# Cross-attention without softmax on eight cores: context chunks 4 to 7 issued on signals, first chunk rounded by halves

## The edit

Signals for the loads, halves for the first chunk, the last wait.

SyncE issues z 4 once VectorE has split chunk 1, z 5 once TensorE has finished chunk 0, z 6 and 7 once it has finished chunk 1, and everything behind them once it has finished chunk 2. ScalarE and VectorE each round two of the first chunk's four blocks, where ScalarE had one and VectorE three. There are seven warm-up matmuls where there were eight. The root of the variance goes ahead of the rounding of chunk 5. The wait for the stores at the end moves from SyncE to GpSimd, and the block ends with GpSimd's drain, which it had left out.

```diff
-    WARM_UP = 8
+    WARM_UP = 7
...
-        block = ctx.enter_context(nc.Block(no_gpsimd_drain=True))
+        block = ctx.enter_context(nc.Block())
...
             for n in range(NB):
+                if n == 4:
+                    sp.wait_ge(z_split, 2)
+                elif n == 5:
+                    sp.wait_ge(chunk_done, 1)
+                elif n == 6:
+                    sp.wait_ge(chunk_done, 2)
                 sp.dma_start(ZT[:, n, :], ctxT[n * P:(n + 1) * P, :]).then_inc(z_loaded[n], 16)
                 if n == 3:
                     sp.dma_start(cols[:, :], columns).then_inc(params_loaded, 16)
+            sp.wait_ge(chunk_done, 3)
             load_weights(THETA_W, theta_wT)
...
-            sp.wait_ge(out_stored, 16 * len(OUT_TILES))
...
+            pool.wait_ge(out_stored, 16 * len(OUT_TILES))
...
-                nc.scalar.copy(Z_high[:, 0, 0:1, 0:P], z_blocks(0)[:, 0:1, :])._wait_ge(z_loaded[0], 16).then_inc(z_first_rounded, 1)
+                nc.scalar.copy(Z_high[:, 0, 0:HB, 0:P], z_blocks(0)[:, 0:HB, :])._wait_ge(z_loaded[0], 16).then_inc(z_first_rounded, 1)
...
-            for n in range(1, 6):
+            for n in range(1, 5):
                 round_z(n)
             root_variance()
+            round_z(5)
             round_z(6)
...
-                nc.vector.tensor_copy(Z_high[:, 0, 1:CB, 0:P], z_blocks(0)[:, 1:CB, :])._wait_ge(z_loaded[0], 16).then_inc(z_first_rounded, 1)
+                nc.vector.tensor_copy(Z_high[:, 0, HB:CB, 0:P], z_blocks(0)[:, HB:CB, :])._wait_ge(z_loaded[0], 16).then_inc(z_first_rounded, 1)
...
                 if n == NB - 1:
                     mm.then_inc(s_filled, 1)
+                elif n < BY_CHUNK and i == CB - 1:
+                    mm.then_inc(chunk_done, 1)
```

More of the change, by code:

```diff
@@ L143, in xattn @@
         z_rounded, z_split, x_rounded, x_split = sem("z_rounded"), sem("z_split"), sem("x_rounded"), sem("x_split")
-        z_doubled, z_first_rounded = sem("z_doubled"), sem("z_first_rounded")
+        z_doubled, z_first_rounded, chunk_done = sem("z_doubled"), sem("z_first_rounded"), sem("chunk_done")
         w_rounded, w_split = sem("w_rounded"), sem("w_split")
```

## The computation

```python
# per batch item: x, x_2 are (C=512, N=1024); CI = 256
g_x     = (g_w @ x_2 + g_b).T
theta_x = (theta_w @ x + theta_b).T
phi_x   = phi_w @ x_2 + phi_b
W  = theta_x @ phi_x / N
y  = (W @ g_x).T
wy = w_w @ y + w_b
out = bn_gamma * (wy - bn_mean) / sqrt(bn_var + 1e-5) + bn_beta + x
```

## Where the time went without the edit

| what | before |
|---|---|
| time, median of 2 runs | 59.06 us (58.28 to 59.85) |
| profiled execution: time, and span of its slowest core | 58.57 us, 57.0 us |
| granted TensorE clock, core 0 | 1.000 |
| TensorE matmul busy | 52.6 us, 92% |
| VectorE, ScalarE busy | 38.5 us, 29.1 us |
| loads, from issue to landing, median: z; x; phi's weights | 7.3; 12.5; 11.6 us |
| data moved in 1.00 to 4.30, 4.30 to 8.60, 8.60 to 12.00 us | 179, 218, 294 GB/s |
| chain of work that ended last: TensorE; DMA | 63%; 20% |

### One profiled run, no edit

How to read it: one execution, slowest core, us unless ns; L and a number is a source line. 1 busy time by engine, 2 the same in 40 slices (tenths; PEclk the granted TensorE clock), 3 DMA queues, 4 the chain that set the end, 5 groups by cost and what they waited for, 6 DMA issues and landing times.

```text
span 57.0 us, 1007 instructions; the slowest of 8 cores (55.6 to 57.0 us)
## 1 busy us (share of the span) xinstructions
PE 52.6 (92%) x308; PEld 47.0 (82%) x308; DVE 38.5 (68%) x87; ACT 29.1 (51%) x59; POOL 1.5 (3%) x7
## 2 busy tenths in 40 slices
PE   2999979999999999999999999999999999999910
PEld 2998958999997977699998999888888888888900
DVE  0039407759993999989799999960494865555830
ACT  2924044096707999995289997091899100000000
POOL 3100000000000014000000000000000000000000
PEclk9999999999999999999999999999999999999999
DMA  0393899999999999710000000000000026555463
GB/s 0 115 295 45 283 323 302 274 306 320 335 298 358 325 250 317 287 57 26 14 11 0 6 0 0 0 0 0 0 0 0 0 101 241 208 185 195 184 249 119
DMA packets 4613, 8.60 MB, mean 151 GB/s; under 512 B 640, under 2 KB 1024, under 8 KB 4608
## 3 DMA queue, kind: packets, MB, share of 16 engines
q1 hardware_dynamic: 4032, 7.62, 43.5%
q10 hardware_dynamic: 576, 0.92, 4.4%
HBM read 6.43 MB, written 2.10 MB: 150 GB/s over the span
## 4 chain that ended last, share of the span: by engine, by line
PE 63%; DMA 20%; SPq 8%; ACT 2%; issue 1%; DVE 1%
PE bank L606 35%; DMA X<-x_dram 20%; PE bank L642 19%; SPq L234 6%; PE bank L731 5%; PE bank L627 2%; SPq L223 1%; ACT X_high L279 1%; DVE ZT L484 1%; SPq L236 1%; ACT ZT L288 1%; PE bank L611 0%; PE bank L615 0%; PE bank L619 0%; PE bank L713 0%
## 5 line engine op out<-in xcount | busy, mean ns | idle before, releaser
L606 PE MATMUL bank<-Z_high,L_high 128*128 128x512 f32 (+1 forms) x36 | 10.1, 365 | 0.0
L484 DVE SCALAR_TENSOR_TENSOR ZT<-bank,scale,X 128x512 f32<-128x512 f32 (+1 forms) x9 | 6.2, 691 | 3.7 <-PE bank L606 3.7
L386 DVE TENSOR_TENSOR Z_low<-ZT,Z_high 128x512 fp32r<-128x512 f32 x8 | 5.4, 691 | 3.6 <-ACT Z_high L268 3.5
L611 PE MATMUL bank<-Z_high 128*128 128x390 f32 (+1 forms) x32 | 7.3, 319 | 0.5 <-ACT Z_high L268 0.5
L606 PEld LDWEIGHTS bank<-Z_high,L_high 128*128 128x128 f32 x36 | 6.6, 188 | 1.2
L268 ACT CAST Z_high<-ZT 128x512 fp32r<-128x512 f32 x7 | 4.3, 622 | 5.4 <-DMA ZT<-ctxT_dram 5.4
L619 PE MATMUL bank<-Z_low,Z_high 128*128 128x384 f32 (+1 forms) x32 | 7.0, 309 | 0.0
L606 PE MATMUL bank<-Z_high,L_low 128*128 128x512 f32 (+1 forms) x18 | 6.6, 365 | 0.0
L642 PE MATMUL bank<-X_high,thetaT_high 128*128 128x512 f32 x16 | 6.4, 402 | 0.0
L615 PE MATMUL bank<-Z_high,Z_low 128*128 128x260 f32 x32 | 6.3, 288 | 0.0
L642 PE MATMUL bank<-X_low,thetaT_high 128*128 128x512 f32 x16 | 6.3, 391 | 0.0
(11 more groups left out here) (85 smaller groups left out, 92.6 us busy)
## 6 DMA issues: line engine op xcount, KB each, us to landing
ZT<-ctxT_dram SPq DMA_DIRECT2D x8, 256.0 KB, 7.3
X<-x_dram SPq DMA_DIRECT2D x8, 256.0 KB, 12.5
out_dram<-ZT SPq DMA_DIRECT2D x4, 256.0 KB, 2.1
out_dram<-ZT ACTq DMA_DIRECT2D x3, 256.0 KB, 2.3
thetaT<-theta_wT_dram SPq DMA_DIRECT2D x1, 512.0 KB, 9.4
phiT<-phi_wT_dram SPq DMA_DIRECT2D x2, 256.0 KB, 11.6
gT<-g_wT_dram SPq DMA_DIRECT2D x1, 512.0 KB, 13.8
wT<-w_wT_dram SPq DMA_DIRECT2D x1, 512.0 KB, 15.2
```

The lines of the kernel that those rows point to most:

```text
L386: return nc.vector.tensor_tensor(dst, whole, high.bitcast(f32), ALU.subtract)
L484: nc.vector.scalar_tensor_tensor(out=stage[:, j, start:start + size], in0=bank[OUT_BANK[n]][:, 0:size], scalar=scale[:, j:j + 1], in1=X[:, ...
L606: last = nc.tensor.matmul(dst, stationary(s), moving(m), start=(n == 0 and q == 0), stop=(n == len(blocks) - 1 and q == len(PASSES) - 1))
L611: nc.tensor.matmul(s_bank(i), Z_high[:, n, i, 0:P], Z_high[:, n, S_BLOCKS[i], :], start=(n == 0), stop=False)
```

## Expected

The prediction took TensorE to bound the kernel behind 20 us, with gains only in the Gram stage, which waits for loads. 0.9 + 0.15 + 0.2 - 0.2, about 1.1 us less from some 58.7, gave 57.6 us, range 56.6 to 58.8.

## Timing with the edit

Run time went up by 3.5%.

The changed kernel takes 60.95 us (median of 11 runs, 60.01 to 61.70), the kernel before 58.27 us (median of 10, 57.77 to 63.42). The ratio, of undisturbed runs alone where the medians are of all, is 1.0354, with a 95% interval of 1.0303 to 1.0404: some 2.1 us more (0.0354 x 58.27), where 1.1 us less had been forecast.

What follows compares the result with a forecast made beforehand.

Steps and rivals of the forecast that it cites:

- z 2 about 1 us earlier: Gram stage, chunk 2: z 2 lands sooner without four later chunks sharing the DMA engines, regaining about 0.9 of 1.2 us lost.
- The first chunk rounded by halves and a warm-up matmul less: Start of the Gram stage: the 0.55 us cast shortens to some 0.4 us and TensorE can use it, 0.15 us.
- x 0 at about 16 us: Transposes after the Gram stage: x 0, issued later behind fewer transfers, lets them follow the earlier Gram stage, perhaps 0.2 us.
- The way in which it could end slower: Idle DMA engines, x 0 near 21.4 us, some 2.5 us unfilled, about 61.2 us; slower by over 2% given 0.10.
- Phi's weights and x 1 to 3 give back 0.2 us: In front of T: these loads come no earlier than before, so about 0.2 us of the gain is lost again.
- The last wait and the drain at zero: End of the kernel: the last wait and GpSimd's drain cost zero, give or take 0.3 us; no row prices them.
- Two rivals: Posed after the measurement, no chance given: late z chunks or ScalarE's order of work by itself, not the engines' lost work.

## Looking back

### Why the prediction was wrong

The cause of the loss is the set of waits that SyncE now makes between the loads. With all of them taken out and every other part of the change kept, cores at full clock took 56.2 us, as before the change (56.3), where the changed kernel's took 58.15. While SyncE waits, the DMA engines run short of work: by 16 us a core had moved 2.76 MB instead of 3.70. Not all of it was lost during the waits. The last of them was over by 11.1 us on every core, and x was issued by 13.8 us, but from 13 to 16 us a core still moved 228 GB/s instead of 311 (means of 8), which is 0.25 of the 0.94 MB. Why loads that had been issued moved so slowly stays open. What came late is theta's weights, x and the last chunks of z, and TensorE began the product that needs S and phi's weights 1.2 us later (23.8 instead of 22.6 us, mean of the profiled cores whose clock did not fall); their spans are 1.5 us longer (57.8 against 56.35). The chain that ended last ran through one of the held-back loads on all eight cores: a late chunk of z on three, x on three, theta's and phi's weights on one each.

Step by step:

- *z 2 about 1 us earlier, because it no longer shares the engines with z 4 to 7: 0.9 us won.* Wrong. ScalarE began to round the third chunk at 7.1 us before and at 6.9 us after (means of 8 cores). The rate drops in 5 to 6 us in either kernel: 86 GB/s on core 5 before, 4 GB/s after. So it was this lull that z 2 waited through, and not four later chunks. The forecast also read it from core 0 alone, where z 2 was rounded at 7.92 us, the latest of the eight cores before the change (5.9 to 7.9).
- *The first chunk rounded by halves and a warm-up matmul less, 0.15 us won.* The casts did shorten, from 0.55 us for VectorE's three blocks to 0.41 us at most, and TensorE began chunk 0 at 4.46 us instead of 4.84 (means of 8). Nothing of it reached the end, since the kernel with all loads at once and these parts kept took as long as before.
- *x 0 at about 16 us: issued some 4 us later, but with fewer transfers ahead of it, and the transposes 0.2 us earlier.* Wrong, and this is the step that decided the sign. SyncE issued x 0 4.9 us later (11.0 instead of 6.0 us, means of 8), and ScalarE began to round it at 18.2 us on average, where it had been 15.6 before; from issue to rounding it took 7.2 us instead of 9.6. So the queueing did shrink, but by less than half of the delay. The step took the 11.43 us from issue to landing for queueing that would shrink with the queue, and forgot that the time is set by the bytes ahead: theta's weights and all of z have to pass first, at some 300 GB/s and only if something is queued. In 7 to 10 us core 5 moved 127 GB/s instead of 272. The sum counted the gain of a shorter queue, and not the loss of an empty one. Nor had it a term for the other loads behind the same waits: theta's weights were rounded 2.8 us late (17.0 instead of 14.1) and z 6 1.2 us late (13.0 instead of 11.8). And it started from core 0 alone, where x 0 was rounded at 17.44 us, the latest of the eight; on the other seven it had been 14.8 to 16.2, so that 16 us was no gain on six of them.
- *The way in which it could end slower: the held-back loads leave the engines idle, x 0 lands 4 us late, 61.2 us.* That was the mechanism in the main, and an end on the slower side by over 2% was given a tenth. That 60.95 was measured so near to 61.2 is in part luck: x 0 came 2.6 us late and not 4, and the kernel before stood at 58.27 and not at 58.7.
- *Phi's weights and x 1 to 3 give back 0.2 us.* No run prices this alone. Of the six cores whose clock did not fall, ScalarE waited for phi's weights on one, core 4, for 0.4 us, and there the chain that ended last ran through them; for x 1 to 3 it waited on none.
- *The last wait and the drain at zero.* Right. Time less the slowest core's span is 1.52 us after and 1.57 us before, and the kernel with all loads at once, which keeps both, took no longer than the kernel before.

Two rivals fell. With ScalarE's copy of S put ahead of x 0, the cores took 58.1 us, as without it: on one core the wait in front of the transposes went, but TensorE had already stood 1.88 us for the last chunks of z. With theta's weights and x 0 issued ahead of z 4, and the signals kept, the engines moved 3.75 MB by 16 us and the cores took 57.3 us; without the signals in that order it was 57.5 us. So in that order, with the engines kept at work, the signals cost nothing. What the order leaves, 1.0 us, goes with z 4 coming late: without the signals z 4 was rounded at 11.6 to 13.4 us, in the kernel before at 9.1 to 11.3, and on one core TensorE waited 1.02 us for it.

The two kinds of wait were also tried alone. The signals for z 4 to 7 cost 1.2 us (57.5 us), the wait in front of theta's weights and all behind them 0.4 us (56.7 us). The first are the dearer ones. Part of it goes with the pace of the first chunk: in one execution with these signals alone a core whose first four matmuls took 0.94 us issued theta's weights at 9.05 us and ended after 55.2 us, less than any core of the profile before (55.6); one whose first four took 1.42 us issued them at 10.27 us and ended after 59.0 us. In the changed kernel the pace does not sort the cores so well: five of its eight profiled cores took 1.42 or 1.43 us for them (three did before the change), and of these core 6 ended after 57.1 us, while the two cores with 0.88 and 0.89 us ended after 57.5 and 57.0 us.

The Trainium skill, "DMA: Bandwidth & Descriptors", in its section on the anatomy of one DMA on the GpSimd path, says that a semaphore wait is made by the issuing sequencer before dispatch, and that the DMA engines just consume their queues. The trace agrees: SyncE's four waits on core 5 add up to 6.0 us, and theta's weights, behind them, were issued at 11.03 us instead of 5.27.

### What to carry to other kernels

A load issued later on a signal is only free if the engines have other bytes to move meanwhile: before holding one back, add up the bytes that must have landed by the time they are needed and compare with the rate of the stretch (here about 300 GB/s from 7 us on, with none to spare until x 0). A long time from issue to landing in a full queue is not slack to be saved. A signal from compute makes the loads as uneven as the compute, and with this metric the slowest of eight cores pays.

### What the runs showed that was not expected

- A queue that ran dry came back slowly. With only the loads from theta's weights on held back, core 2 issued theta's weights at 11.15 us; in 11 to 12 us its engines moved 2 GB/s at a busy share of 0.01, in 12 to 13 us 78 GB/s, and in 13 to 14 us 319 GB/s. Full rate came about 2 us after the issue. The Trainium skill, "DMA: Bandwidth & Descriptors", section on latency and other measured facts, puts the first byte at some 600 ns for loads issued by an engine such as SyncE. On core 2 it took longer: there was nearly nothing for 0.85 us (11.15 to 12.0). The cores differed: core 3 of the same execution, issuing at 10.92 us, moved 295 GB/s in 12 to 13 us, and core 1, issuing at 10.60 us, stood at 229 GB/s in 13 to 14 us. What fills the time between was not tried.
- All eight cores had a lull early on, before and after the change: the slower of the two stretches 4 to 5 and 5 to 6 us ran at 74 to 162 GB/s before and at 2 to 141 GB/s after, though in the kernel before loads of 256 KB or more were being issued all the time. Its cause stays open.
- The first four matmuls took from 0.83 to 1.43 us on different cores of the same execution, while the clock column says 1.00 for both. Before the change it was three cores of eight above 1.4 us, after it five. With the loads at once the same shorter warm-up cost nothing in the span. The cause stays open.
